# Expert 6 in split operands, experts 2 and 3 by halves, and VectorE and GpSimd work moved within the expert stage

## What was changed

Expert 6 leaves the list of native experts, so its second products are split in three passes, with `high` and `low` on its four units and its low weights 512 columns wide. Experts 2 and 3 are ordered (2, first half), (3, first half), (2, second half), (3, second half). The queue that broadcasts the gate rows stores the second half's gates only when the first row of that half is wanted. The late gating of expert 0's output moves from units 24 and 25 to units 18 and 20. GpSimd makes the low weights of experts 6 and 7 after nine units have been gated.

```diff
-        NATIVE = (0, 1, 2, EXPERTS - 2, EXPERTS - 1)
+        NATIVE = (0, 1, 2, EXPERTS - 1)
         LAST = UNITS - 2 * FIRST
-        ORDER = [0, 1, 4, 5, 2, 3] + list(range(6, LAST))
+        ORDER = [0, 1, 4, 5, 2, 3, 6, 7, 8, 9, 12, 13, 10, 11] + list(range(14, LAST))
...
-            for h in range(HALVES):
-                sp.wait_ge(gateT_ready[h], 1)
-                sp.dma_start(half(gates, h), half(gateT, h)).then_inc(gates_out[h], 16)
-                sp.wait_ge(gates_out[h], 16)
-                e = PAIRS[h][0]
-                sp.dma_start(rows_at(h), half(gates, h)[e:e + 1, :].broadcast_to([128, HT])).then_inc(rows_in[h], 16)
-            for k in range(HALVES, len(PAIRS)):
+            stored = 0
+            for k in range(len(PAIRS)):
                 e, h = PAIRS[k]
+                if h == stored:
+                    sp.wait_ge(gateT_ready[h], 1)
+                    sp.dma_start(half(gates, h), half(gateT, h)).then_inc(gates_out[h], 16)
+                    sp.wait_ge(gates_out[h], 16)
+                    stored += 1
...
-            for e in range(4, EXPERTS):
+            for e in range(4, EXPERTS - 2):
+                low_weights(e)
+            pool.wait_ge(gated, 9)
+            for e in range(EXPERTS - 2, EXPERTS):
                 low_weights(e)
...
-                elif p in (LAST, LAST + 1):
-                    late_gate(0, p - LAST)
-                elif p in (LAST + 2, LAST + 3):
-                    late_sum(p - LAST - 2)
+                elif p in (18, 20):
+                    late_gate(0, (p - 18) // 2)
+                elif p in (26, 27):
+                    late_sum(p - 26)
```

## What the kernel has to compute

```python
tokens = x.reshape(-1, hidden)                      # 1024 x 128
logits = tokens @ router_w.T
topv, topi = jax.lax.top_k(logits, K)               # K = 2
w = jax.nn.softmax(topv, axis=-1).astype(tokens.dtype)
gate = jnp.zeros((T, n_experts), tokens.dtype).at[jnp.arange(T)[:, None], topi].add(w)
out = jnp.zeros_like(tokens)
for e in range(n_experts):                          # 8 experts
    h = jax.nn.gelu(tokens @ w1[e].T, approximate=False)   # 256 wide
    y = h @ w2[e].T
    out = out + gate[:, e:e + 1] * y
```

## Where the time went without the edit

| | |
|---|---|
| time, median of 3 runs | 134.56 us (133.93 to 134.71) |
| the profiled execution's own time | 134.62 us |
| its span | 132.9 us |
| TensorE (PE) busy | 114.5 us, 86% |
| VectorE (DVE) busy | 114.1 us, 86% |
| ScalarE (ACT) busy | 82.2 us, 62% |
| GpSimd (POOL) busy | 33.2 us, 25% |
| mean granted clock of TensorE | 0.961 |

### Profiler output for the unedited kernel

The page is one execution under the profiler, slowest core; times in us unless marked ns, Lnnn a source line. Parts: engine busy times, 40 slices in busy tenths (PEclk is TensorE's granted clock), DMA queues, the critical chain, the costliest instruction groups (busy, mean ns, idle before and its releaser), DMA issues.

```text
span 132.9 us, 1959 instructions
## 1 busy us (share of the span) xinstructions
PE 114.5 (86%) x582; PEld 82.7 (62%) x582; DVE 114.1 (86%) x333; ACT 82.2 (62%) x162; POOL 33.2 (25%) x58
## 2 busy tenths in 40 slices
PE   6999989999999999999999998975999940059990
PEld 4678767558565688887665677864888510036870
DVE  5778989879998999969978599888898999799892
ACT  3245277636666777888447045276868999991740
POOL 2005600360347920033000375546011030100000
PEclk9999999999999999999999999999999999555999
DMA  4997000000219934232000000000000000000004
GB/s 104 322 419 320 8 0 0 0 0 5 79 46 285 379 115 108 101 86 64 15 5 0 0 0 2 0 0 5 2 0 0 0 2 0 0 0 0 0 5 158
DMA packets 4413, 8.76 MB, mean 66 GB/s; under 512 B 417, under 2 KB 1825, under 8 KB 4146
## 3 DMA queue, kind: packets, MB, share of 16 engines
q1 hardware_dynamic: 4400, 8.63, 19.4%
q10 hardware_dynamic: 2, 0.00, 0.0%
HBM read 8.07 MB, written 0.56 MB: 65 GB/s over the span
## 4 chain that ended last, share of the span: by engine, by line
PE 55%; DVE 23%; issue 10%; ACT 5%; POOL 4%; DVEq 0%; POOLq 0%; ACTq 0%
PE bank L1510 8%; PE bank L1459 6%; PE bank L1461 6%; PE bank L1464 5%; PE bank L1490 4%; PE bank L1337 4%; DVE amax_u L1203 3%; DVE amax_g L1203 3%; PE bank L1363 2%; PE bank L1358 2%; PE bank L1357 2%; PE bank L1343 2%; DVE hidden L1245 2%; DVE nx L1250 2%; DVE inv L1127 2%
## 5 line engine op out<-in xcount | busy, mean ns | idle before, releaser
L591 ACT ACTIVATE hidden<-bank 128x512 f32<-128x512 f32 x32 | 18.6, 595 | 15.7 <-PE bank L1464 15.6
L1337 PE MATMUL bank<-zero 128*128 128x256 f16 x110 | 18.1, 323 | 11.4 <-ACT ng L740 10.1
L1337 PEld LDWEIGHTS bank<-zero 128*128 128x128 f16 x110 | 12.4, 115 | 15.3 <-ACT ng L740 11.0
L1459 PE MATMUL bank<-xhi,we_hi 128*128 128x512 f32 x32 | 17.1, 533 | 0.0
L437 POOL TENSOR_TENSOR rstd<-var,neg_half 128x4 f32<-128x4 f32 x7 | 7.1, 1015 | 22.7 <-DVE var L796 22.7
L1461 PE MATMUL bank<-xhi,we_lo 128*128 128x512 f32 x32 | 12.6, 395 | 0.0
L1464 PE MATMUL bank<-xlo,we_hi 128*128 128x512 f32 x32 | 12.0, 395 | 0.0
L1510 PE MATMUL bank<-hidden,wexp 128*128 128x512 f32 x24 | 11.9, 592 | 0.0
L450 POOL TENSOR_TENSOR we_lo<-wexp,we_hi 128x256 fp32r<-128x256 f32 (+1 forms) x8 | 8.0, 1008 | 11.8 <-DVE gate L967 8.6
L1038 DVE TENSOR_TENSOR low_parts<-hidden,high_parts 128x512 fp32r<-128x512 f32 x12 | 9.4, 787 | 0.9 <-ACT high_parts L597 0.8
L1032 DVE TENSOR_TENSOR hidden<-hidden,q_exp 128x512 f32<-128x512 f32 x12 | 8.7, 740 | 0.8 <-DMA q_exp<-gates 0.5
(11 more groups left out here) (283 smaller groups left out, 295.1 us busy)
## 6 DMA issues: line engine op xcount, KB each, us to landing
wexp<-in_experts SPq DMA_DIRECT2D x2, 1024.0 KB, 7.9
q_exp<-gates SPq DMA_DIRECT2D x6, 256.0 KB, 3.2
q_soft<-gates SPq DMA_DIRECT2D x6, 256.0 KB, 3.8
wq<-in_lpbq SPq DMA_DIRECT2D x1, 576.0 KB, 9.8
stream<-in_x SPq DMA_DIRECT2D x2, 256.0 KB, 4.0
xn<-gates SPq DMA_DIRECT2D x1, 512.0 KB, 6.2
x<-gates SPq DMA_DIRECT2D x1, 512.0 KB, 7.0
pa<-in_packa SPq DMA_DIRECT2D x1, 325.5 KB, 3.2
```

What stands on the lines that cost most here:

```text
L591: act.activation(ge[p % NB][:, :], bank[4 + p % NB][:, :], ACT.Gelu).then_inc(gelu_done, 1)
L1337: mm(bank[b][:, 0:256], zero16[:, 0:128], zero16[:, 0:256], start=True, stop=True)
L1459: mm(out_, w_hi[e][:, k], half(xhi, h), start=True, stop=False)
```

## Timing with the edit

Run time went up by 0.55%.

| | before | after |
|---|---|---|
| time, median of 20 runs each | 134.23 us | 134.94 us |
| ratio to before | | 1.0055, 95% interval 1.004 to 1.007 |
| span of the profiled execution | 132.9 us | 133.2 us |
| TensorE busy | 114.5 us | 113.0 us |
| VectorE busy | 114.1 us | 117.5 us |

The kernel became 0.7 us slower, half a per cent. TensorE has less to do and VectorE more. The two spans differ by only 0.3 us because the profiled execution after was early by 0.65 us already at VectorE's weight values (37.71 us, before 38.36), ahead of what the change touches. So I measure the stage from the start of that operation to the start of VectorE's second sum of the experts: 74.68 - 38.36 = 36.32 us before, 75.00 - 37.71 = 37.29 us after. The stage grew by 0.97 us. From the second sum to the end of the span it is 58.2 us in both.

The account below looks back on a forecast made before the run. The prediction took the expert stage, 32 to 74 us, to be bound by TensorE matmuls end to end. Only the split of expert 6 entered the sum: 134.56 - 0.68 = 133.9 us, range 133.0 to 134.8 us.

Parts of the forecast that it names:

- The gain of the split: Expert 6's four second-layer products on TensorE, 0.86 us each, become three passes of 0.23 us: 0.68 us off the chain.
- I expect no new wait: VectorE, two gatings of 0.68 us moved to units 18 and 20: idle 0.43 and 0.59 us there, no new wait.
- GpSimd's postponed work has slack until units 24 and later: GpSimd's postponed work in the expert stage: slack until units 24 and later, no cost entered in the sum.
- The order by halves: Experts 2 and 3 on TensorE: total unchanged, inputs in time as expert 3's first-half gates come before the second half's.
- The wait at unit 23: Unit 23's last pass takes 0.46 us instead of 0.23, behind a VectorE subtraction of 1.21 us; that should stay.
- The other side that was named: VectorE not catching up after unit 20 holds TensorE at units 21 to 25: 1.36 less 0.68 us, 135.2 us; no separate chance.

## Afterwards

### Why the prediction was wrong

The prediction was 133.9 us, faster by half a per cent; measured was 134.94 us against 134.23, slower by half a per cent. The expert stage has 32 units, numbered in their order (one expert, one half of the tokens, one half of its hidden width). TensorE does one second product per unit. VectorE multiplies the unit by its gates (a gating) and, where the product is split, subtracts a rounded copy to get the low part, which the third pass of the product needs. The cause is a new wait of TensorE for VectorE's low part, 0.53 us at unit 19 and 0.72 us at unit 21 (the steps of 1.39 us grew to 1.92 and 2.11 us). It comes where two parts of the change meet on VectorE: GpSimd's postponed weight differences and rows slow VectorE's operations there from 0.68 us to as much as 1.70 us, 2.4 us in all from 49 to 57 us, and the two moved gatings use up the room in which VectorE would have caught up. With the GpSimd work put back early the wait was gone, and the kernel took 134.38 us, against 134.04 for the kernel before. With the gating put back instead it was gone too, and the kernel took 134.43 us, against the same 134.04. With the split and the moved gating alone, on the kernel before, it did not come, and the kernel took 133.8 us against 134.12. With everything as in the change, but GpSimd's work after four gated units instead of nine, it was gone and the time was 134.23 us against 134.12, a ratio of 1.0008 (0.9988 to 1.0028) where the change has 1.0055 (1.004 to 1.007).

- **The gain of the split: right.** Four products of 0.86 us as three passes of 0.23 us were to save 0.68 us. The steps of units 24 and 25 fell from 1.56 and 1.55 us to 1.39 and 1.40, and the tail with the other two from 4.30 to 3.98 us, 0.64 us in all.
- **"I expect no new wait" after the moved gatings: the step that failed.** It was argued from VectorE's idle times of 0.43 and 0.59 us in the profile before, and from low parts ready over 1 us early. For the gatings alone that nearly held: in the kernel with only them and the split there was no wait at units 19 and 21, and 0.18 us more at unit 23. But that room was counted as if nothing else would draw on it. From unit 16 to unit 21 TensorE took 9.02 us before (the steps are 1.40, 1.39, 1.73, 1.39, 1.72 and 1.39 us). VectorE needs six times two operations at 0.60 us apart, 7.2 us, and 8.4 us with two gatings: it fits. In the changed kernel it also lost 2.4 us beside the postponed work and 0.8 us beside a later subtraction of GpSimd that every one of these kernels has (`wT_lo`, 58.30 us): 11.6 us in all (11.7 us in the trace, from 49.29 to 61.02 us). It was 1.4 us ahead at unit 15 (low part ready at 49.29 us, used at 50.70), and 9.02 + 1.4 us does not cover that; the step times add up to 10.40 us instead. Without the gatings it is 10.4 us, which the lead covered, to 0.04 us at unit 21. That the second loss is needed for the wait at unit 21 is read from the trace, and was not tested.
- **"GpSimd's postponed work has slack until units 24 and later": true, and beside the point.** It was late for nobody who reads its results. What it did was to hold up VectorE while it ran. I asked when the work is due and not whom it disturbs, though the profile before showed it: VectorE's pair of gatings from 41.32 us took 1.96 us beside GpSimd's subtractions, while the pair from 37.15 us took 1.29 us. There TensorE had native products (not split) of 0.86 us at 1.55 us a unit, and the loss was hidden. These are the lines of the kernel before (start us, us, operation):

```profile
37.15 1.29 DVE L1032 TENSOR_TENSOR hidden<-hidden,q_exp 128x512 f32<-128x512 f32 x2 [0.18 <-ACT hidden L591]
...
41.32 1.96 DVE L1032 TENSOR_TENSOR hidden<-hidden,q_exp 128x512 f32<-128x512 f32 x2 [0.51 <-DMA q_exp<-gates]
```

```profile
40.86 1.88 POOL L450 TENSOR_TENSOR we_lo<-wexp,we_hi 128x256 fp32r<-128x256 f32 x2 [1.26 <-ACT we_hi L544]
...
61.62 1.14 POOL L485 TENSOR_TENSOR wT_lo<-wT,wT_hi 128x384 fp32r<-128x384 f32 x1 [2.10 <-ACT wT L615]
```

- **The order by halves (experts 2 and 3, first for one half of the tokens and then for the other) "leaves TensorE's total as it is, and its inputs arrive in time": right only together with the postponement.** In the changed kernel unit 10 took 1.61 us. With the GpSimd work early it took 2.56 us, because a split unit now stands third, right behind VectorE's 2.45 us of weight values and beside GpSimd's subtractions. With both the work early and the gating back the kernel took 135.1 us, against 134.04 for the kernel before. The postponement bought 0.95 us at unit 10 and, with the gatings moved, paid 1.25 us at units 19 and 21, 0.13 us at unit 16 and 0.17 us at unit 23.
- **The wait at unit 23 was to stay at 0.2 us.** It grew by 0.2 us (1.62 to 1.84 us), as VectorE came to it late. The prediction put the wait on a subtraction that waited for ScalarE and ran 1.21 us. Some 0.5 us of that length is GpSimd again: the subtraction ran from 62.09 us beside GpSimd's of 1.14 us, the last line of the profile just shown.
- **The other side that was named**, a VectorE that does not catch up, 135.2 us, is what came. It began at unit 19 rather than after unit 20, and GpSimd was not in it. It had 0.68 us more than before and 0.71 us was measured, but that the sizes agree is luck: the moved gatings without the postponed work cost 0.18 us at unit 23 and nothing at units 19 and 21.

The sum as the trace has it, against before: +0.13 us at unit 16, +0.53 at 19, +0.72 at 21, +0.22 at 23, -0.32 at 24 and 25 and -0.32 in the tail are +0.96 us, and the stage grew by 0.97 us. What the order by halves adds at units 10 and 11 (0.12 us) it takes off at 12 and 13 (0.13 us).

### What to carry to other kernels

Before work of a side engine is moved in time, ask two questions: when is its result due, and whose operations will run beside it in the new place. Room on an engine is spent once, so two moves that each fit have to be counted together, in the units where they fall and not against the busy share. And test a bundle of moves by taking each back alone and both together; here the kernel before took 134.04 us, each part put back alone gave 134.38 and 134.43 us, and both together 135.1 us, which no single run would have told.

### What the runs showed of the hardware

VectorE was held up by GpSimd as if by a lock rather than by a shared rate. In the changed kernel GpSimd's two subtractions start at 48.77 and 50.42 us and run 1.68 and 1.18 us. The VectorE product that starts at 49.31 us ends at 51.01, some 0.6 us after the first of them ended at 50.45; the next starts at 50.93 and ends at 52.15, some 0.6 us after the second ended at 51.60. A third case is the product of 1.50 us at 58.92 us: it ends 0.56 us after GpSimd's `wT_lo` subtraction. About 0.6 us is what such an operation needs by itself (they start 0.60 us apart when none waits), so each seems to have done nothing until GpSimd was through. The Trainium skill, page "SBUF — State Buffer", section "SBUF: two separate sides", says just that: the port pair that the two engines share is "an exclusive lock, not a bandwidth split", held for a whole instruction by the one that starts first, when the VectorE operation has two SBUF inputs and GpSimd's reads SBUF. For these three subtractions the trace agrees, and the products and subtractions that were slowed have two SBUF inputs. It agrees from the other side too: the VectorE subtraction that had started first, at 48.61 us, kept its 0.68 us, and GpSimd's, begun at 48.77 us, took 1.68 us, while one of the same size at 27.32 us took 1.27 us. An operation of the same size with one input in PSUM was not slowed, though this was seen only beside small GpSimd operations: a product of bank and gate rows took 0.69 us from 46.96 us in the kernel before while GpSimd worked from 46.53 to 47.32 us on a single partition.

Size did not tell how much GpSimd's work disturbs. Its three operations on a single partition, 0.84, 0.90 and 0.80 us long in the changed kernel, took VectorE's from 0.68 to 0.88, 0.94 and 0.95 us, while its four on 128 partitions by 16 elements, 2.53 us together, left four VectorE operations at 0.70 us each. All of them read SBUF, so a lock over their whole length in the trace would have cost VectorE more than that; here the measurement decides, and the rule does not hold for these small operations as the trace times them. Why they cost so little was not tested.

A cheaper product on TensorE needs room on VectorE: a split product saves 0.17 us on TensorE and costs VectorE a 0.6 us slot. With the split alone the kernel took 134.53 us against 134.04, a ratio of 1.0022 (0.999 to 1.0055), so no gain was seen. Part of that went to a wait of 0.34 us at unit 10 beside GpSimd's wider subtraction.
